# The first step of a two-wave iteration, written out wave after wave on each engine

## Chip, cores and metric

The program runs on 8 cores of one Trainium2 chip. Each core takes 8 of the 64 graphs and no core talks to another. The metric is the device time of the slowest core in microseconds, as the median of several runs.

## The reference, cut to what matters

```python
x = x + gnn(layernorm(x), adj)          # gnn: for r in 1..4, mask(adj == r) x, times weight[r], summed; plus bias
h = layernorm(x)
for _ in range(30):                     # "step"
    h = h + 0.01 * tanh(h)
    h = h * sigmoid(h)                  # silu
    h = layernorm(h, ln_w, ln_b)        # over the last axis, eps 1e-5
    h = h @ W.T + b
x = x + h
```

x has the shape (64, 128, 128): 64 graphs, 128 nodes, 128 channels, all float32. The constants ln_w and ln_b are folded into W and b: a step multiplies by a centred, scaled W (w_eff), multiplies each row by its reciprocal standard deviation (the root) and adds a bias row (b_row).

## The kernel before

A core holds all its data on chip. Its 8 graphs (g) are 4 duos (j, two graphs of 128x128 side by side, so 128x256), and the duos are 2 waves (w) of two: wave 0 is duos 0 and 1 (graphs 0 to 3), wave 1 duos 2 and 3 (graphs 4 to 7). The engines are programmed by hand, each with its own list of instructions in a fixed order; semaphores tie them together. Nothing reorders them but the text of the program.

Stage one (to about 21 us) is the graph layer: statistics and root of x, the masks, sums over neighbours on PE (`gather`, L598), the four weights (`weigh`, L610), then on DVE `add_gnn(j)` (L501), `x1_stats(j)` (L403), the three root steps of `root_step(1, w, k)` (L421, L428, L432) and `first_h(j)` (L511), two instructions a duo, which leaves the first H. DVE also makes b_raw (L532) and b_row (L536) from the weights.

Stage two is 30 steps. One step of a duo passes these operations, in this order:
- ACT `tanh(i, j)` (L368): T from H.
- H + T: for duos 1 and 2 on DVE (`add_tanh`, L546, into U), for duos 0 and 3 on PE as two products with the identity (`h_plus_tanh`, L660 for H and L664 for T, into PSUM).
- ACT `silu(i, j)` (L373): G from that sum.
- DVE `g_stats(i, j)` (L403): mean and variance of G. With both duos of a wave there, `root_step(n, w, 0)`, `(n, w, 1)`, `(n, w, 2)` (L421, L428, L432, three dependent instructions for all four graphs of the wave) give the root.
- PE `turn(i, j)` (L669): two transposes of G; ACT `copy_gt(i, j)` (L377) copies them out of PSUM.
- PE `product(i, g)` (L675): one product a graph with w_eff, two records each in the profile.
- The result, H of the next step: for graphs 0, 1, 2, 4, 6, 7 on DVE (`result`, L562, times the root plus b_row); for graphs 3 and 5 on ACT (`scaled_result`, L385, times the root, into V) and then on POOL (`add_bias`, L309).

In the kernel before all 30 steps have the same order on each engine. On ACT: four tanh, four silu, four copies, the scaled results of graphs 3 and 5. On DVE: two adds, statistics of duos 0, 1, 2, root step 0 of wave 0, statistics of duo 3, the other root steps of the two waves by turns with the result of graph 0 ahead of wave 1's last, then five results. On PE: the sums of duos 0 and 3, all turns, all eight products. In step 0 alone, between H's product and tanh's product of duo 0, PE has `warm_up(10)` (L616), ten products of zeros that nobody reads; other such products stand at the program's start. POOL makes x1b, which the last step adds to the result, one duo in each of steps 0 to 3, each behind that step's silu of duo 0 (`with_b_raw`).

Of the kernel before, what the change touches and what calls it, by code (L numbers as in the profile page):

```python
# [28 lines left out]
ALU = mybir.AluOpType  # L29
ACT = mybir.ActivationFunctionType  # L30
AX = mybir.AxisListType

CORES = 8
P = 128
R = 4
STEPS = 30
# [3 lines left out]
DUOS = GRAPHS // DUO  # L40
WAVES = 2
PER_WAVE = DUOS // WAVES
# [9 lines left out]
HSCALE = 100.0  # L52
# [39 lines left out]
WARM_AT_START = 17  # L92
WARM_AFTER_LOAD = 3
WARM_PER_MASK = (1, 1, 3)
WARM_BEFORE_STEPS = 10


BY_ACT = (3, 5)
# [9 lines left out]
def build(nc, x, adj_t, gw, vectors, fw, out):  # L108
    ctx = ExitStack()
    with ctx:  # L110
# [156 lines left out]
        @block.gpsimd  # L267
        def _(pool):
            nc.gpsimd.memset(ident[:], 0.0).then_inc(zeroed, 1)
            nc.gpsimd.memset(factors[:], 0.0).then_inc(zeroed, 1)  # L270
            nc.gpsimd.memset(coefs[:], 0.0).then_inc(zeroed, 1)
            pool.wait_ge(zeroed, 3)
            nc.gpsimd.affine_select(out=ident[:], in_=ident[:], compare_op=ALU.not_equal, fill=1.0, base=0,
                                    pattern=[[-1, P]], channel_multiplier=1).then_inc(ident_ready, 1)

            for w in range(WAVES):
                nc.gpsimd.memset(blocks(factors[:, w])[:, :, ONE_AT], 1.0)
            for i, factor in enumerate(ROOT_FACTORS):
# [12 lines left out]
            for j in range(PER_WAVE):  # L291
                with_bias(j)
            pool.wait_ge(hi_ready[3], 1)
            nc.gpsimd.tensor_tensor(fw_w[:], fw_sb[:], lnw_row, ALU.mult).then_inc(fw_scaled, 1)
            nc.gpsimd.tensor_tensor(fw_b[:], fw_sb[:], lnb_row, ALU.mult).then_inc(fw_scaled, 1)
            for j in range(PER_WAVE, DUOS):
                with_bias(j)

            def with_b_raw(j):
                pool.wait_ge(x1_ready[j], 1)  # L300
                pool.wait_ge(silu_ready[0], j + 1)
                nc.gpsimd.tensor_tensor(x1b[:, j], x1[:, j], b_raw[:].unsqueeze(1).to_broadcast([P, DUO, P]),
                                        ALU.add).then_inc(x1b_ready[j], 1)

            def add_bias(i, g):
                j, e = divmod(g, DUO)
                final = i == STEPS - 1
                pool.wait_ge(scaled[g], i + 1)
                nc.gpsimd.tensor_tensor((o_sb if final else H)[:, j, e], V[:, j, e],  # L309
                                        x1b[:, j, e] if final else b_row[:], ALU.add).then_inc(biased[g], 1)  # L310

            pool.wait_ge(b_raw_ready, 1)
            pool.wait_ge(b_row_ready, 1)
            for i in range(STEPS):
                if i < DUOS:
                    with_b_raw(i)
                for g in BY_ACT:
                    add_bias(i, g)
# [3 lines left out]
        def _(act):  # L322
# [61 lines left out]
                act.wait_ge(root_op[w], root_ops(FIRST_STEP + i))  # L384
                nc.scalar.activation(V[:, j, e], result_ps(g), ACT.Copy, scale=root_of(g)).then_inc(scaled[g], 1)  # L385

            for i in range(STEPS):
                for stage in (tanh, silu, copy_gt):
                    for j in range(DUOS):
                        stage(i, j)  # L390
                for g in BY_ACT:
                    scaled_result(i, g)
# [3 lines left out]
        def _(dve):  # L396
# [38 lines left out]
            def root_steps(n, w, first, last):  # L435
                for k in range(first, last + 1):
                    root_step(n, w, k)
# [84 lines left out]
            root_step(1, 0, 1)
            nc.vector.reduce_sum(b_sum[:], fw_b[:], AX.X)
            root_step(1, 0, 2)
            dve.wait_ge(w_mean_step, 1)
            ts(w_mean[:], w_mean[:], 1.0 / P, None, ALU.mult).then_inc(w_mean_step, 1)
            dve.wait_ge(w_mean_step, 2)
            ts(w_cent[:], fw_w[:], w_mean[:, 0:1], HSCALE, ALU.subtract, ALU.mult).then_inc(w_cent_ready, 1)
            first_h(0)
            first_h(1)  # L530
            dve.wait_ge(w_turned, 1)
            tt(b_raw[:], bt_ps, fb_row, ALU.add).then_inc(b_raw_ready, 1)  # L532
            add_gnn(2)
            x1_stats(2)
            dve.wait_ge(b_raw_ready, 1)
            ts(b_row[:], b_raw[:], HSCALE, None, ALU.mult).then_inc(b_row_ready, 1)  # L536
            add_gnn(3)
            x1_stats(3)
            root_steps(1, 1, 0, 2)
            first_h(2)  # L540
            first_h(3)


            def add_tanh(i, j):
                dve.wait_ge(tanh_ready[j], i + 1)
                tt(U[:, j], H[:, j], T[:, j], ALU.add).then_inc(sum_ready[j], 1)  # L546
# [19 lines left out]

            LAST_OF_DUO = (1, 2, 4, 6)

            for i in range(STEPS):
                n = FIRST_STEP + i  # L570
                for j in SUM_BY_DVE:
                    add_tanh(i, j)
                g_stats(i, 0)
                g_stats(i, 1)
                g_stats(i, 2)
                root_step(n, 0, 0)
                g_stats(i, 3)

                for k in range(ROOT_OPS - 1):
# [9 lines left out]
        def _(pe):  # L589
# [24 lines left out]
            def warm_up(n):  # L614
                for _ in range(n):
                    nc.tensor.matmul(warm_ps, zeros[:], zeros[:], start=True, stop=True)  # L616
# [38 lines left out]
            def h_plus_tanh(i, j):  # L655

                pe.wait_ge(h_ready[j], i + 1)
                if i > 0:
                    pe.wait_ge(gt_ready[j], i)
                nc.tensor.matmul(u_ps[j], ident[:], H[:, j], start=True, stop=False)  # L660
                if i == 0 and j == 0:
                    warm_up(WARM_BEFORE_STEPS)
                pe.wait_ge(tanh_ready[j], i + 1)
                nc.tensor.matmul(u_ps[j], ident[:], T[:, j], start=False, stop=True).then_inc(sum_ready[j], 1)  # L664

            def turn(i, j):
                pe.wait_ge(silu_ready[j], i + 1)
                for e in range(DUO):
                    last = nc.tensor.transpose(gt_ps[j][:, e], G[:, j, e], ident[:])  # L669
                last.then_inc(turned[j], 1)  # L670

            def product(i, g):
                j, e = divmod(g, DUO)
                pe.wait_ge(gt_ready[j], i + 1)
                nc.tensor.matmul(result_ps(g), g_t[:, j, e], w_eff[:], start=True, stop=True).then_inc(product_ready[g], 1)  # L675

            for i in range(STEPS):
                for j in SUM_BY_PE:
                    h_plus_tanh(i, j)
                for j in range(DUOS):  # L680
                    turn(i, j)
                for g in PRODUCTS:
                    product(i, g)
# [36 lines left out]
```

## Time and profile before

| | us |
|---|---|
| median of 3 runs (lowest, highest) | 169.54 (168.65, 169.65) |
| the profiled execution's own time | 169.42 |
| its span, slowest core (6) | 167.4 |
| spans of all cores | 166.2 to 167.4 |

The span is from the first to the last instruction of a core. The profile names engines: PE is TensorE's products, PEld its weight loads, DVE VectorE, ACT ScalarE, POOL GpSimd. In a row of a timeline stand the start in us from the span's start, the time from the first start to the last end of the instructions merged in it, the engine, the line of the program, the operation, what it writes and reads, their count, and in brackets how long the engine was idle ahead of it and what ended that. The rows shown are of the slowest core.

### The profile page before, as it was taken

Reading aid. Unit: us, or ns where it says so; the run is one execution under the profiler, and the core shown is the slowest. Engines: PE = TensorE matmul, PEld = TensorE weight load, DVE = VectorE, ACT = ScalarE, POOL = GpSimd, SP = SyncE. Lnnn points to the kernel's source line nnn. Section 1 sums busy time; section 2 is a strip of 40 time slices with the busy share of each in tenths; the row PEclk is TensorE's granted clock in tenths of the full one; section 3 lists DMA queues with packets and bytes.
Section 4 is the critical chain, followed back from the end, with each engine's and each line's share of the span. In section 5 each row is a group of like instructions: output and inputs, shape, how many; then the busy total and the mean of one; then the engine's idle time right before and its main releaser. Section 6 shows DMA issues by size and latency. Waiting matters only on the chain.

```text
span 167.4 us, 3795 instructions; the slowest of 8 cores (166.2 to 167.4 us)
## 1 busy us (share of the span) xinstructions
PE 162.9 (97%) x1112; PEld 142.4 (85%) x1112; DVE 151.9 (91%) x601; ACT 140.5 (84%) x442; POOL 36.1 (22%) x100
## 2 busy tenths in 40 slices
PE   7999999999999999999999999999999999999991
PEld 7968988988888888898888888898888788898881
DVE  1399899999999999999999999999999999999993
ACT  4096549999999999999999999999999899999990
POOL 4035112333112222221112222222111222222112
PEclk9999999999999999999999999999999999999998
DMA  6700000000000000000000000000000000000003
GB/s 112 268 11 4 2 0 0 2 4 2 0 2 4 0 0 2 6 0 0 0 4 0 2 2 0 4 0 0 0 6 0 2 0 4 2 0 0 0 4 125
DMA packets 1604, 2.40 MB, mean 14 GB/s; under 512 B 176, under 2 KB 816, under 8 KB 1584
## 3 DMA queue, kind: packets, MB, share of 16 engines
q1 hardware_dynamic: 1152, 1.64, 2.8%
q10 hardware_dynamic: 432, 0.52, 1.7%
q8 instruction: 9, 0.15, 0.3%
q14 instruction: 11, 0.09, 0.2%
HBM read 1.64 MB, written 0.52 MB: 13 GB/s over the span
## 4 chain that ended last, share of the span: by engine, by line
DVE 45%; ACT 29%; PE 12%; issue 11%; ACTq 0%; DVEq 0%
DVE st L403 26%; ACT T L368 19%; DVE root L432 9%; ACT V L385 5%; PE ps L616 5%; ACT G L373 5%; PE ps L610 4%; DVE factors L421 4%; DVE factors L428 3%; PE ps L598 2%; DVE H L562 2%; DVE H L511 1%; DVE o_sb L562 1%; ACTq L384 0%; DVE x L501 0%
## 5 line engine op out<-in xcount | busy, mean ns | idle before, releaser
L675 PE MATMUL ps<-w_eff,g_t 128*128 128x128 f32 x480 | 64.4, 287 | 0.0
L675 PEld LDWEIGHTS ps<-w_eff,g_t 128*128 128x128 f32 x480 | 59.0, 190 | 1.9
L562 DVE SCALAR_TENSOR_TENSOR H<-ps,root,b_row 128x128 f32<-128x128 f32 x174 | 50.3, 346 | 0.8
L403 DVE BATCH_NORM_STATS2 st<-G 128x6 f32<-128x256 f32 x120 | 45.2, 423 | 4.2 <-ACT G L373 0.2
L309 POOL TENSOR_TENSOR H<-V,b_row 128x128 f32<-128x128 f32 x58 | 26.4, 454 | 101.9 <-ACT V L385 101.9
L368 ACT ACTIVATE T<-H 128x256 f32<-128x256 f32 x120 | 43.1, 407 | 4.1 <-DVE H L511 3.3
L664 PE MATMUL ps<-T,ident 128*128 128x256 f32 x120 | 37.5, 394 | 0.1
L660 PE MATMUL ps<-H,ident 128*128 128x256 f32 x120 | 35.9, 381 | 0.0
L377 ACT COPY g_t<-ps 128x256 f32<-128x256 f32 x120 | 35.9, 396 | 0.0
L669 PE MATMUL ps<-ident,G 128*128 128x128 f32 x240 | 32.3, 277 | 0.0
L669 PEld LDWEIGHTS ps<-ident,G 128*128 128x128 f32 x240 | 27.6, 140 | 4.7
L385 ACT ACTIVATE V<-ps,root 128x128 f32<-128x128 f32 x60 | 22.0, 367 | 10.1 <-DVE root L432 8.6
L664 PEld LDWEIGHTS ps<-T,ident 128*128 128x128 f32 x120 | 20.2, 189 | 7.6 <-ACT T L368 6.0
L546 DVE TENSOR_TENSOR U<-H,T 128x256 f32<-128x256 f32 x60 | 22.6, 418 | 0.2 <-ACT T L368 0.2
L373 ACT ACTIVATE G<-ps 128x256 f32<-128x256 f32 x60 | 22.4, 374 | 0.0
L660 PEld LDWEIGHTS ps<-H,ident 128*128 128x128 f32 x120 | 18.4, 190 | 3.8 <-DVE H L511 0.3
L373 ACT ACTIVATE G<-U 128x256 f32<-128x256 f32 x60 | 21.3, 405 | 0.0
L432 DVE TENSOR_TENSOR_SCAN root<-factors,coefs 128x64 f32<-128x64 f32 x64 | 18.3, 286 | 0.0
L616 PE MATMUL ps<-zeros 128*128 128x128 f32 x70 | 11.0, 327 | 1.1 <-DVE zeros L399 1.1
L616 PEld LDWEIGHTS ps<-zeros 128*128 128x128 f32 x70 | 10.6, 236 | 1.3 <-DVE zeros L399 1.1
L421 DVE TENSOR_SCALAR factors<-st 128x16 f32<-128x16 f32 x64 | 11.0, 172 | 0.2
L428 DVE TENSOR_SCALAR factors<-factors 128x40 int32<-128x40 int32 x64 | 11.1, 173 | 0.0
(46 smaller groups left out, 60.1 us busy)
## 6 DMA issues: line engine op xcount, KB each, us to landing
out<-o_sb SPq DMA_DIRECT2D x2, 256.0 KB, 2.3
x_in<-in_x SPq DMA_DIRECT2D x2, 128.0 KB, 3.7
adj_in<-in_adj ACTq DMA_DIRECT2D x2, 128.0 KB, 4.4
x_in<-in_x SPq DMA_DIRECT2D x1, 256.0 KB, 6.3
adj_in<-in_adj ACTq DMA_DIRECT2D x1, 256.0 KB, 6.8
gw_sb<-in_L_gnn_weight SPq DMA_DIRECT2D x1, 256.0 KB, 7.0
rows<-in_vectors SPq DMA_DIRECT2D x1, 256.0 KB, 5.8
fw_sb<-in_L_ffn_W SPq DMA_DIRECT2D x1, 64.0 KB, 6.9
```

Of the source, the lines that this page charges most:

```text
L368: nc.scalar.activation(T[:, j], H[:, j], ACT.Tanh, scale=1.0 / HSCALE).then_inc(tanh_ready[j], 1)
L373: nc.scalar.activation(G[:, j], source, ACT.Silu, scale=1.0 / HSCALE).then_inc(silu_ready[j], 1)
L377: nc.scalar.copy(g_t[:, j], gt_ps[j]).then_inc(gt_ready[j], 1)
L385: nc.scalar.activation(V[:, j, e], result_ps(g), ACT.Copy, scale=root_of(g)).then_inc(scaled[g], 1)
L403: nc.vector.bn_stats(st[:, j], src[:, j].rearrange("p g c -> p c g")).then_inc(stats_ready[j // PER_WAVE], 1)
L432: nc.vector.tensor_tensor_scan(root[:, w], factors[:, w], coefs[:, factor_of(n)], 0.0, ALU.mult, ALU.add).then_inc(root_op[w], 1)
L562: done = stt(out=(o_sb if final else H)[:, j, e], in0=result_ps(g), scalar=root_of(g), in1=x1b[:, j, e] if final else b_row[:], op0=ALU.mu ...
L616: nc.tensor.matmul(warm_ps, zeros[:], zeros[:], start=True, stop=True)
L660: nc.tensor.matmul(u_ps[j], ident[:], H[:, j], start=True, stop=False)
L664: nc.tensor.matmul(u_ps[j], ident[:], T[:, j], start=False, stop=True).then_inc(sum_ready[j], 1)
L669: last = nc.tensor.transpose(gt_ps[j][:, e], G[:, j, e], ident[:])
L675: nc.tensor.matmul(result_ps(g), g_t[:, j, e], w_eff[:], start=True, stop=True).then_inc(product_ready[g], 1)
```

## The change

Step 0 is taken out of the loops of ACT, DVE and PE and written out by itself; the loops run from step 1. In step 0:
- ACT does tanh, silu and the copies of wave 0 first, then tanh of wave 1, silu of duo 2, the scaled result of graph 3, silu of duo 3, the copies of wave 1, the scaled result of graph 5.
- DVE adds tanh of duo 1 ahead of `add_gnn(3)`. It does the statistics of G of duo 0 between the first and second of `root_step(1, 1, k)`, the root of x1 in wave 1, and those of duo 1 ahead of `first_h(2)`. Wave 0's root in step 0 stands between and behind the two halves of wave 1's first H. The results of graphs 0, 1 and 2 come ahead of the statistics of wave 1.
- PE turns wave 0 and multiplies graphs 0, 1, 3, 2 ahead of duo 3's sum; two products of zeros are left of ten, and they stand behind wave 0's turns.
- POOL's x1b of duo 0 waits for silu of duo 2 instead of duo 0.

```diff
-WARM_BEFORE_STEPS = 10
+WARM_BEFORE_STEPS = 2
...
-                pool.wait_ge(silu_ready[0], j + 1)
+                pool.wait_ge(silu_ready[2 if j == 0 else 0], j + 1)
...
-            for i in range(STEPS):
+            for j in range(PER_WAVE):
+                tanh(0, j)
+            for j in range(PER_WAVE):
+                silu(0, j)
+            for j in range(PER_WAVE):
+                copy_gt(0, j)
+            for j in range(PER_WAVE, DUOS):
+                tanh(0, j)
+            silu(0, 2)
+            scaled_result(0, BY_ACT[0])
+            silu(0, 3)
+            for j in range(PER_WAVE, DUOS):
+                copy_gt(0, j)
+            scaled_result(0, BY_ACT[1])
+
+            for i in range(1, STEPS):
...
+            add_tanh(0, 1)
             add_gnn(3)
             x1_stats(3)
-            root_steps(1, 1, 0, 2)
+            root_step(1, 1, 0)
+            g_stats(0, 0)
+            root_step(1, 1, 1)
+            root_step(1, 1, 2)
+            g_stats(0, 1)
             first_h(2)
+            root_step(FIRST_STEP, 0, 0)
             first_h(3)
...
+            n = FIRST_STEP
+            root_step(n, 0, 1)
+            root_step(n, 0, 2)
+            add_tanh(0, 2)
+            for g in (0, 1, 2):
+                result(0, g)
+            g_stats(0, 2)
+            g_stats(0, 3)
+            root_steps(n, 1, 0, 2)
+            for g in (4, 7, 6):
+                result(0, g)
+
+            for i in range(1, STEPS):
...
-                if i == 0 and j == 0:
-                    warm_up(WARM_BEFORE_STEPS)
...
-            for i in range(STEPS):
+            h_plus_tanh(0, 0)
+            for j in range(PER_WAVE):
+                turn(0, j)
+            warm_up(WARM_BEFORE_STEPS)
+            for g in (0, 1, 3, 2):
+                product(0, g)
+            h_plus_tanh(0, 3)
+            for j in range(PER_WAVE, DUOS):
+                turn(0, j)
+            for g in (5, 4, 7, 6):
+                product(0, g)
+
+            for i in range(1, STEPS):
```

The new text shifts the line numbers. DVE, from wave 1's root of x1 into step 0, before (the first three rows are that root, the next is the first H of duos 2 and 3):

```order
L421 TENSOR_SCALAR factors<-st 128x4x4
L428 TENSOR_SCALAR factors<-factors 128x4x5x2
L432 SCALAR_TENSOR_TENSOR root<-factors,coefs 128x64
L511 TENSOR_SCALAR H<-x,st,root 128x128 x4
L546 TENSOR_TENSOR U<-H,T 128x256 x2
L403 BN_STATS st<-G 128x6 x3
L421 TENSOR_SCALAR factors<-st 128x4x4
L403 BN_STATS st<-G 128x6
L428 TENSOR_SCALAR factors<-factors 128x4x5x2
L421 TENSOR_SCALAR factors<-st 128x4x4
L432 SCALAR_TENSOR_TENSOR root<-factors,coefs 128x64
L428 TENSOR_SCALAR factors<-factors 128x4x5x2
```

The same engine in the changed kernel, from the same root step on (L436, L443, L447 are the three root steps, L418 statistics, L526 the first H, L531 the add of tanh, L547 results):

```order
L436 TENSOR_SCALAR factors<-st 128x4x4
L418 BN_STATS st<-G 128x6
L443 TENSOR_SCALAR factors<-factors 128x4x5x2
L447 SCALAR_TENSOR_TENSOR root<-factors,coefs 128x64
L418 BN_STATS st<-G 128x6
L526 TENSOR_SCALAR H<-x,st,root 128x128 x2
L436 TENSOR_SCALAR factors<-st 128x4x4
L526 TENSOR_SCALAR H<-x,st,root 128x128 x2
L443 TENSOR_SCALAR factors<-factors 128x4x5x2
L447 SCALAR_TENSOR_TENSOR root<-factors,coefs 128x64
L531 TENSOR_TENSOR U<-H,T 128x256
L547 SCALAR_TENSOR_TENSOR H<-ps,root,b_row 128x128 x3
```

Two rows of statistics of G have moved into wave 1's root of x1 and ahead of its H; wave 0's root of step 0 has moved between and behind the two H rows; three results now stand ahead of the statistics of duos 2 and 3, where one stood ahead of wave 1's last root step.

ACT in step 0 before, up to tanh of step 1 (the second L385 of the pair is graph 5):

```order
L368 ACTIVATE T<-H 128x256 x4
L373 ACTIVATE G<-ps 128x256
L373 ACTIVATE G<-U 128x256 x2
L373 ACTIVATE G<-ps 128x256
L377 COPY g_t<-ps 128x256 x4
L385 ACTIVATE V<-ps,root 128x128 x2
L368 ACTIVATE T<-H 128x256 x4
```

ACT in step 0 of the changed kernel, up to the same tanh:

```order
L368 ACTIVATE T<-H 128x256 x2
L373 ACTIVATE G<-ps 128x256
L373 ACTIVATE G<-U 128x256
L377 COPY g_t<-ps 128x256 x2
L368 ACTIVATE T<-H 128x256 x2
L373 ACTIVATE G<-U 128x256
L385 ACTIVATE V<-ps,root 128x128
L373 ACTIVATE G<-ps 128x256
L377 COPY g_t<-ps 128x256 x2
L385 ACTIVATE V<-ps,root 128x128
L368 ACTIVATE T<-H 128x256 x4
```

The silus and copies of wave 0 have moved ahead of wave 1's tanh, and graph 3's scaled result between the silus of wave 1. Graph 5's is still the last ahead of tanh of step 1.

## Rows read from the trace of the kernel before

**Rows 1.** Windows, step 1: length; busy of PE, PEld, DVE, ACT, POOL; PEclk; DMA
```profile
27.47:32.15 4.68, 4.68 (x34) 4.09 (x33) 4.50 (x19) 4.33 (x15) 1.64 (x3) 1.00 0.00 0
```

**Rows 2.** Chain that ended last: start, length, what
```profile
31.52 0.29 DVE root L432
...
31.89 0.29 ACT V L385
```

**Rows 3.** Timeline of DVE: start, length, engine, line, out<-in, count, idle before
```profile
20.98 0.42 DVE L501 TENSOR_TENSOR x<-ps,xg 128x256 f32<-128x256 f32 x1 [0.36 <-PE ps L610]
...
21.90 0.18 DVE L421 TENSOR_SCALAR factors<-st 128x16 f32<-128x16 f32 x1
22.12 0.18 DVE L428 TENSOR_SCALAR factors<-factors 128x40 int32<-128x40 int32 x1
22.34 0.29 DVE L432 TENSOR_TENSOR_SCAN root<-factors,coefs 128x64 f32<-128x64 f32 x1
22.67 1.12 DVE L511 TENSOR_SCALAR H<-x,st,root 128x128 f32<-128x128 f32 x4
23.70 0.76 DVE L546 TENSOR_TENSOR U<-H,T 128x256 f32<-128x256 f32 x2
24.54 1.10 DVE L403 BATCH_NORM_STATS2 st<-G 128x6 f32<-128x256 f32 x3
25.55 0.16 DVE L421 TENSOR_SCALAR factors<-st 128x16 f32<-128x16 f32 x1
25.62 0.43 DVE L403 BATCH_NORM_STATS2 st<-G 128x6 f32<-128x256 f32 x1
...
26.16 0.29 DVE L432 TENSOR_TENSOR_SCAN root<-factors,coefs 128x64 f32<-128x64 f32 x1
26.37 0.16 DVE L428 TENSOR_SCALAR factors<-factors 128x40 int32<-128x40 int32 x1
...
26.83 0.28 DVE L432 TENSOR_TENSOR_SCAN root<-factors,coefs 128x64 f32<-128x64 f32 x1
27.03 1.38 DVE L562 SCALAR_TENSOR_TENSOR H<-ps,root,b_row 128x128 f32<-128x128 f32 x5
```

**Rows 4.** Timeline of ACT
```profile
19.29 0.73 ACT L368 ACTIVATE T<-H 128x256 f32<-128x256 f32 x2
23.30 0.93 ACT L368 ACTIVATE T<-H 128x256 f32<-128x256 f32 x2 [3.29 <-DVE H L511]
24.14 0.36 ACT L373 ACTIVATE G<-ps 128x256 f32<-128x256 f32 x1
24.40 0.71 ACT L373 ACTIVATE G<-U 128x256 f32<-128x256 f32 x2
25.02 0.38 ACT L373 ACTIVATE G<-ps 128x256 f32<-128x256 f32 x1
25.30 1.20 ACT L377 COPY g_t<-ps 128x256 f32<-128x256 f32 x4
...
27.20 0.37 ACT L385 ACTIVATE V<-ps,root 128x128 f32<-128x128 f32 x1 [0.28 <-DVE root L432]
27.47 1.14 ACT L368 ACTIVATE T<-H 128x256 f32<-128x256 f32 x3
```

**Rows 5.** Timeline of PE
```profile
20.71 0.60 PE L660 MATMUL ps<-H,ident 128*128 128x256 f32 x2
21.14 2.39 PE L616 MATMUL ps<-zeros 128*128 128x128 f32 x20
23.38 0.60 PE L664 MATMUL ps<-T,ident 128*128 128x256 f32 x2
...
25.73 2.15 PE L675 MATMUL ps<-w_eff,g_t 128*128 128x128 f32 x16
```

**Rows 6.** Warm-up products, 3 to 5 us, then 5.5 to 9: min/median/max ns
```profile
L616 PE MATMUL ps<-zeros x11: 421/421/421, 2.7 to 4.8; 128*128 128x128 f32 x11
...
L616 PE MATMUL ps<-zeros x27: 274/275/421, 5.3 to 8.9; 128*128 128x128 f32 x27
```

More of the change, by code:

```diff
@@ L512, in first_h, with add_tanh, g_stats, result @@
                 last.then_inc(h_ready[j], 1)
+            def add_tanh(i, j):
+                dve.wait_ge(tanh_ready[j], i + 1)
+                tt(U[:, j], H[:, j], T[:, j], ALU.add).then_inc(sum_ready[j], 1)
+            def g_stats(i, j):
+                dve.wait_ge(silu_ready[j], i + 1)
+                statistics(j, G)
+            def result(i, g):
+                j, e = divmod(g, DUO)
+                final = i == STEPS - 1
+                dve.wait_ge(product_ready[g], i + 1)
+                wait_root(FIRST_STEP + i, j // PER_WAVE)
+                if i == 0:
+                    dve.wait_ge(b_row_ready, 1)
+                if final:
+                    dve.wait_ge(x1b_ready[j], 1)
+                done = stt(out=(o_sb if final else H)[:, j, e], in0=result_ps(g), scalar=root_of(g),
+                           in1=x1b[:, j, e] if final else b_row[:], op0=ALU.mult, op1=ALU.add)
+                if g in LAST_OF_DUO:
+                    done.then_inc((o_ready if final else h_ready)[j], 1)
+            LAST_OF_DUO = (1, 2, 4, 6)
             add_gnn(0)
@@ L536, in _ @@
             ts(b_row[:], b_raw[:], HSCALE, None, ALU.mult).then_inc(b_row_ready, 1)
+            add_tanh(0, 1)
             add_gnn(3)
             x1_stats(3)
-            root_steps(1, 1, 0, 2)
+            root_step(1, 1, 0)
[3 more added lines that the diff above has]
+            g_stats(0, 1)
             first_h(2)
+            root_step(FIRST_STEP, 0, 0)
             first_h(3)
-            def add_tanh(i, j):
-                dve.wait_ge(tanh_ready[j], i + 1)
-                tt(U[:, j], H[:, j], T[:, j], ALU.add).then_inc(sum_ready[j], 1)
-            def g_stats(i, j):
-                dve.wait_ge(silu_ready[j], i + 1)
-                statistics(j, G)
-            def result(i, g):
-                j, e = divmod(g, DUO)
-                final = i == STEPS - 1
-                dve.wait_ge(product_ready[g], i + 1)
-                wait_root(FIRST_STEP + i, j // PER_WAVE)
-                if i == 0:
-                    dve.wait_ge(b_row_ready, 1)
-                if final:
-                    dve.wait_ge(x1b_ready[j], 1)
-                done = stt(out=(o_sb if final else H)[:, j, e], in0=result_ps(g), scalar=root_of(g),
-                           in1=x1b[:, j, e] if final else b_row[:], op0=ALU.mult, op1=ALU.add)
-                if g in LAST_OF_DUO:
-                    done.then_inc((o_ready if final else h_ready)[j], 1)
-            LAST_OF_DUO = (1, 2, 4, 6)
-            for i in range(STEPS):
+            n = FIRST_STEP
[10 more added lines that the diff above has]
+            for i in range(1, STEPS):
                 n = FIRST_STEP + i
@@ L675, in product @@
                 nc.tensor.matmul(result_ps(g), g_t[:, j, e], w_eff[:], start=True, stop=True).then_inc(product_ready[g], 1)
-            for i in range(STEPS):
+            h_plus_tanh(0, 0)
[10 more added lines that the diff above has]
+            for i in range(1, STEPS):
                 for j in SUM_BY_PE:
```

## Prediction

> **What bounds the kernel now.** I read the stages first [rows 1]: in a step of the second stage every main engine is nearly full (DVE 4.50 of 4.68 us, ACT 4.33), so an edit is worth what it does to the order of the chain, not to an idle engine. Then the chain of waits [rows 2]: in step 1 the root of the second wave (`root_step(n, 1, 2)`, 31.52) releases the scaled result of graph 5 on ACT (31.89). In step 0 the same pair stands at 26.83 and 27.20, and tanh of the next step starts 0.27 later, at 27.47 [rows 3, 4]. 31.89 less 27.20 is 4.69 us: a loop from graph 5's scaled result, over four tanh, the silus, the statistics and the second wave's root, back to it. The change touches step 0 only; step 1 begins for ACT right behind graph 5's scaled result, in both programs. So one number decides: **when graph 5's scaled result starts in step 0**, 27.20 in the kernel before. The 29 steps behind it and the stores are the same instructions.
>
> What goes ahead of it: DVE is idle for 0.36 us until 20.98, when PE has the last graph's sum [rows 3]; ACT is idle for 3.29 us until 23.30, when the second wave's first H is there [rows 4]; PE fills with ten warm-up products (20 records) from 21.14 until tanh's product at 23.38 [rows 5]. That idle time of ACT and PE is what the change puts to use.
>
> **The change part by part.** Times are from the span's start. What an instruction holds its engine for, when the next one doesn't depend on it, is less than its duration: statistics 0.34 (three from 24.54, the next row at 25.55), H 0.26 (four from 22.67 to 23.70), U 0.34 (two in 0.76, one 0.42), a result 0.26 (five in 1.38), the scan 0.21 (26.16 to 26.37), the factors between independent work 0.07 (25.55 to 25.62); in a dependent row a root step takes 0.22 (21.90 to 22.34 is two), and the scan 0.33 to its reader (22.34 to 22.67) [rows 3]. On ACT: silu from PSUM 0.26, silu from U 0.31 (two from 24.40 to 25.02), a scaled result 0.27, a copy 0.27 (four in 1.20, one 0.396) [rows 4]. A waiting instruction starts 0.03 to 0.04 behind the end of what it waits for (silu ends 24.50, statistics 24.54).
>
> 1. `add_tanh(0, 1)` moved ahead of `add_gnn(3)`: 0.34 us at about 20.55, its tanh being done at 20.02 (19.29 and 0.73 [rows 4]). It lies in the 0.36 of idle time: cost 0, and 0.34 of DVE work leaves the later stretch.
>
> 2. Warm-up of 10 becomes 2, behind the turns. H's product for duo 0 starts at 20.71; tanh's can follow at 21.14, where the warm-ups now start. It takes 0.60 [rows 5], so silu(0, 0) starts at 21.83 and ends 22.19 (0.36), instead of 24.14 to 24.50. silu(0, 1) from U, done at 20.97, follows at 22.09 to 22.49. That is 2.3 us early, in ACT's idle time.
>
> 3. DVE from 21.90, where both orders still agree (`root_step(1, 1, 0)`). Statistics of duo 0 now stand between it and the next root step, and wait for silu: 22.23. Behind them on DVE stands the second wave's own root, for which its H, tanh and all that follows wait. So: root step 22.57 (before: 22.12), scan 22.79 (22.34), statistics of duo 1 at 23.00 (silu is done at 22.49, no wait), H of duo 2 at 23.34 and 23.60 (22.67 and 22.93), factors of the first wave's root 23.85, H of duo 3 at 23.92 and 24.18, root step 24.44, scan 24.66, U of duo 2 at 24.87, results of graphs 0, 1, 2 at 25.21, 25.47, 25.73, statistics of duo 2 at 25.99, of duo 3 not before 26.33.
>
> 4. ACT's second wave: tanh of duo 2 at 23.97, of duo 3 at 24.55 (H ends 24.52) to 24.96 (before 23.82, the second of the two from 23.30, ended at 24.23). silu(0, 2) waits for U, which DVE queued behind two root steps: 25.29 and 0.03 gives 25.32; scaled result of graph 3 at 25.63; silu(0, 3) at 25.90 (its PE sum, 0.75 behind tanh as before, 24.98 against 24.23, is there at 25.71), end 26.28. Statistics of duo 3 thus start at 26.33, where ACT and DVE come out together.
>
> 5. The second wave's root is now three dependent steps with nothing between: 26.33 and 0.43 and 0.03 is 26.79, then 27.01, scan 27.23. The scaled result follows the scan by 0.37 (26.83 to 27.20): **27.60 against 27.20, 0.40 us later.** Other inputs don't decide: duo 2 is copied by about 26.85, and the product for graph 5 takes about 0.41 (two records 0.12 apart, 0.287 long) to 27.3 [rows 5]. Duo 3's turn takes about 0.4, copy 0.4, four products at 0.25 each with gaps of 0.1 [rows 4, 5]: the last is done at about 28.1, result 6 at 28.5, and tanh of duo 3 in step 1 is due at about 28.9 (28.51 and 0.40). Not late.
>
> Why an order that uses idle engines loses 0.40: before, graph 0 was the one result ahead of the second wave's scan, now there are three, +0.52. The add that went forward gives back 0.34, the old wait of statistics for silu (24.38 to 24.54) 0.16; the new wait costs 0.11. The rest, 0.27, is root steps: in step 0 the two waves' steps lay between each other and beside statistics; now the second wave's are a dependent row (statistics to scan 0.90, of which statistics alone would hold 0.34), which costs 0.39 more, and 0.12 of it comes back where statistics fill the second wave's earlier root. The first wave's H is ready 1.5 us early (25.81, result 1's end, against 27.37) but its tanh in step 1 is written behind graph 5's scaled result on ACT, so that nobody takes it.
>
> POOL's x1b for duo 0 now waits for silu of duo 2, at 25.7. Its reader is the last step, and the add for graph 3 behind it on POOL is read by tanh(1, 1) at about 28.2: cost 0, and some tenths if POOL were slow by more than a microsecond. SP's queue and all DMAs stay as they were.
>
> **Sum.** The profiled execution took 169.42 us; 169.42 and 0.40 is 169.82, taken as 169.8. (It lies 0.12 below the median of the three runs, 169.54.) Bounds: below, if every wait of the new order vanished (0.11 at silu, 0.10 at silu(0, 2), the root steps at 0.07 instead of 0.22, four times 0.15), 0.8 less, so a gain of 0.4: 169.0. Above, each of the four hand-overs PE to ACT to DVE in items 2 to 5 late by 0.15: 170.4, and half of that again in step 1, 170.7. About 1% (1.7 us) is what a measurement of this kernel can tell from no change.
>
> **The clock.** Eight warm-up products go, and between 21.74 (tanh's product done) and about 23.4 (first product) PE has four turns and two warm-ups; later gaps are below 0.7 us. The granted clock (PEclk) is 1.00 in the step shown [rows 1], the 2.4 GHz level. What the lower level costs shows at the start: the same zero product took 421 ns up to 4.8 us, 275 ns later [rows 6], and eleven from 2.7 to 4.8 us are 0.21 apart against 0.12 (20 in 2.39 [rows 5]). Sixteen products and eight turns at 0.21, and eight 256-wide ones at twice their 0.22, are 8.5 us against the step's 4.69: 3.8 us more for each step at 1.2 GHz. I take it that the clock holds, since PE is occupied for some two thirds of 20.7 to 28.1.
> The Trainium skill (TensorE: Matmul & The Clock Gate, Part 1: The HAM clock gate) says that the throttled state is the default and that activity of the array releases it; by that rule taking warm-ups away can cost the full rate. What it would make of the time is the rival C below; this trace shows no fall inside the steps, so it neither bears out nor excludes it for a thinner stretch.
>
> **Rivals.**
> A, forecast, 169.8: the 0.40 of the second wave's late root is carried unchanged through 29 steps. Chance 0.70.
> B, the new order pays: waits close up and graph 5's scaled result comes at 26.8 to 27.2. 169.0 to 169.4. For it: ACT and PE take 2.3 us of work into idle time. Against: DVE's row from 22.23 to 27.23 has hardly a hole, and two more results stand in it. Chance 0.17.
> C, the other side, slower by over 1%: the clock falls to 1.2 GHz in the thinned stretch and comes back during step 0 or 1. With two thirds of a step at the low level it is 0.4 and 2.5: 172.3. It decides from a third of a step on (1.3 of 3.8 us). For it: the eight warm-ups. Against: gaps are short. Chance 0.05.
> D, a larger delay: silu(0, 0) or the turns come late because PE's order puts duo 3's sum behind the first wave's products; every tenth there goes through DVE's queue. 170.4. Chance 0.06.
> E, the change reaches what it offers: step 1's tanh starts on the early H, 1.6 us sooner, 167.8. It would need ACT to pass graph 5's scaled result, which is ahead of it in ACT's order. Chance 0.02.
>
> **How the numbers follow.** Forecast 169.8. The range reaches over A, B and most of D with a tenth or two for the spread of the runs (168.65 to 169.65 before): 169.0 to 170.8; C, E and tails are left out. Faster by over 1% (below 167.8): E and little else, 0.02. Slower by over 1% (above 171.2): C and the tail of D, 0.07. Within: 0.91.
>
> **What would show it.** Right: silu(0, 0) near 21.8; statistics of G at 22.2 ahead of the second root step; H of duo 2 near 23.3; graph 5's scaled result near 27.6, followed by a period of 4.68 to 4.69; clock 1.00. Wrong: the scaled result at or before 27.2 (B), a clock below 1 or products of 421 ns in step 0 (C), first tanh of step 1 before the scaled result (E), or a step period other than 4.69.

## Result and the profile after

The changed kernel takes 169.86 us (median of 20 runs) against 169.52 for the kernel before (20 runs). Each kernel has an execution far above the others (188.81 and 186.53 us), in which the chip ran in a slower state, and the ratio is formed without them: 1.0028, 95% interval 1.0015 to 1.0041 (the two medians alone give 1.0020). The change makes the kernel 0.25 to 0.7 us slower, a difference that many repeated runs resolve and that is far within 1%. The profiled execution took 169.13 us, its spans are 166.5 to 167.2 us; it is the lowest of the 20, and its slowest core reached `add_gnn(3)` at 20.25 instead of 20.98 [rows 3], so the two profiled executions can't be set against each other as wholes.

The graph layer ahead of the change ends at another instant from core to core and run to run, so the best measure of the change is a distance inside one core: **D, from the start of `add_gnn(3)` on DVE to the start of graph 5's scaled result on ACT in step 0**. Before it is 27.20 less 20.98, 6.22 us [rows 3, 4]. DVE in the changed kernel, on its slowest core (3), from `add_gnn(3)` into step 0's results (start, time, engine, line, what, count):

```profile
20.25 0.42 DVE L516 TENSOR_TENSOR x<-ps,xg 128x256 f32<-128x256 f32 x1
...
21.17 0.18 DVE L436 TENSOR_SCALAR factors<-st 128x16 f32<-128x16 f32 x1
21.46 0.43 DVE L418 BATCH_NORM_STATS2 st<-G 128x6 f32<-128x256 f32 x1
21.81 0.17 DVE L443 TENSOR_SCALAR factors<-factors 128x40 int32<-128x40 int32 x1
22.01 0.29 DVE L447 TENSOR_TENSOR_SCAN root<-factors,coefs 128x64 f32<-128x64 f32 x1
22.22 0.41 DVE L418 BATCH_NORM_STATS2 st<-G 128x6 f32<-128x256 f32 x1
22.54 0.59 DVE L526 TENSOR_SCALAR H<-x,st,root 128x128 f32<-128x128 f32 x2
...
24.05 0.40 DVE L531 TENSOR_TENSOR U<-H,T 128x256 f32<-128x256 f32 x1
24.37 0.86 DVE L547 SCALAR_TENSOR_TENSOR H<-ps,root,b_row 128x128 f32<-128x128 f32 x3
25.15 0.75 DVE L418 BATCH_NORM_STATS2 st<-G 128x6 f32<-128x256 f32 x2
25.93 0.31 DVE L436 TENSOR_SCALAR factors<-st 128x16 f32<-128x16 f32 x1
26.28 0.18 DVE L443 TENSOR_SCALAR factors<-factors 128x40 int32<-128x40 int32 x1
26.50 0.29 DVE L447 TENSOR_TENSOR_SCAN root<-factors,coefs 128x64 f32<-128x64 f32 x1
26.88 0.87 DVE L547 SCALAR_TENSOR_TENSOR H<-ps,root,b_row 128x128 f32<-128x128 f32 x3
```

ACT there, up to tanh of step 1:

```profile
21.04 0.38 ACT L373 ACTIVATE G<-ps 128x256 f32<-128x256 f32 x1 [1.76 <-PE ps L694]
...
21.95 0.68 ACT L377 COPY g_t<-ps 128x256 f32<-128x256 f32 x2 [0.22 <-PE ps L699]
23.16 0.42 ACT L368 ACTIVATE T<-H 128x256 f32<-128x256 f32 x1 [0.53 <-DVE H L526]
23.75 0.42 ACT L368 ACTIVATE T<-H 128x256 f32<-128x256 f32 x1 [0.17 <-DVE H L526]
24.49 0.42 ACT L373 ACTIVATE G<-U 128x256 f32<-128x256 f32 x1 [0.32 <-DVE U L531]
24.81 0.35 ACT L385 ACTIVATE V<-ps,root 128x128 f32<-128x128 f32 x1
25.06 0.37 ACT L373 ACTIVATE G<-ps 128x256 f32<-128x256 f32 x1
...
26.88 0.37 ACT L385 ACTIVATE V<-ps,root 128x128 f32<-128x128 f32 x1 [0.55 <-DVE root L447]
27.15 1.45 ACT L368 ACTIVATE T<-H 128x256 f32<-128x256 f32 x4
```

D is now 26.88 less 20.25, 6.63: **0.41 us longer**. Over all eight cores of the two profiles D is 6.22 or 6.23 before and 6.63 to 6.65 now. Silu of duo 0 starts 0.79 behind `add_gnn(3)` instead of 3.16. But H of duo 2 starts at 2.29 (22.54) instead of 1.69, since its root waits behind statistics of duo 0 (21.46, themselves 0.29 behind the row at 21.17) and H behind those of duo 1. Tanh of duo 3 is at 3.50 instead of 2.84, silu of duo 3 at 4.81 (25.06) instead of 4.04. The scaled result of step 1 comes 4.69 after that of step 0, as before, and so to the end: that of the last step stands 142.34 to 142.51 behind `add_gnn(3)` before and 142.73 to 142.90 now.

One row wasn't foreseen. The first root step of the second wave (25.93) took 0.31 us and its follower starts 0.35 behind it; before, the first step of such a dependent row takes 0.18 with 0.22 to the follower (21.90 and 22.12 [rows 3]). POOL at that time:

```profile
25.07 0.72 POOL L302 TENSOR_TENSOR x1b<-x,b_raw 128x256 f32<-128x256 f32 x1 [8.53 <-ACT G L373]
25.75 0.45 POOL L309 TENSOR_TENSOR H<-V,b_row 128x128 f32<-128x128 f32 x1
```

Its add for graph 3 stood behind x1b and ran from 25.75 to 26.20; DVE's step ended at 26.24.

Windows of the changed kernel across step 0 (length, busy of PE, PEld, DVE, ACT and POOL with their counts, granted clock, DMA):

```profile
20.00:22.00 2.00, 1.52 (x10) 0.97 (x9) 1.74 (x6) 0.73 (x3) 0.00 (x0) 1.00 0.00 0
22.00:24.00 2.00, 1.79 (x15) 1.60 (x14) 1.96 (x9) 1.30 (x4) 0.00 (x0) 1.00 0.00 0
24.00:26.00 2.00, 1.87 (x9) 0.91 (x9) 1.97 (x8) 1.52 (x6) 0.93 (x2) 1.00 0.00 0
26.00:28.00 2.00, 1.92 (x12) 1.49 (x13) 1.70 (x7) 1.43 (x5) 0.66 (x2) 1.00 0.00 0
```

PE had real gaps in the first window (1.52 of 2 us) and the granted clock stayed 1.00, the 2.4 GHz level, with eight zero products fewer. The recorded clock alone doesn't settle it: in the kernel before it also reads 1.00 from 2.7 to 4.8 us, where the zero products took 421 ns [rows 6]. The length of the products does: from 20 to 32 us those of 128x128 have a median of 275 ns and the turns of 273, as in the kernel before, and none takes 421.

### The profile page after: what moved, and what is told of

Its sections match the earlier page's. It is cut to its first block, busy times and chain, and to the rows that moved or that the text cites. A ratio compares the mean times of both kernels' runs of the same rounds, so it can differ in the third digit from the quotient of the medians.

```text
span 167.2 us, 3763 instructions; the slowest of 8 cores (166.5 to 167.2 us)
## 1 busy us (share of the span) xinstructions
PE 161.7 (97%) x1096; PEld 139.8 (84%) x1096; DVE 152.2 (91%) x601; ACT 141.0 (84%) x442; POOL 36.1 (22%) x100
## 4 chain that ended last, share of the span: by engine, by line
DVE 45%; ACT 29%; PE 12%; issue 11%; ACTq 0%; DVEq 0%
DVE st L418 26%; ACT T L368 19%; DVE root L447 9%; ACT G L373 5%; ACT V L385 5%; PE ps L648 5%; PE ps L642 4%; DVE factors L436 4%; DVE factors L443 3%; DVE H L547 2%; PE ps L630 2%; DVE H L526 1%; DVE o_sb L547 1%; ACTq L384 0%; PE ps L694 0%
## 5 line engine op out<-in xcount | busy, mean ns | idle before, releaser
L547 DVE SCALAR_TENSOR_TENSOR H<-ps,root,b_row 128x128 f32<-128x128 f32 x174 | 50.3, 345 | 0.9
L418 DVE BATCH_NORM_STATS2 st<-G 128x6 f32<-128x256 f32 x120 | 45.3, 423 | 4.2 <-ACT G L373 0.2
L699 PE MATMUL ps<-ident,G 128*128 128x128 f32 x240 | 32.8, 278 | 0.6 <-ACT G L373 0.5
L385 ACT ACTIVATE V<-ps,root 128x128 f32<-128x128 f32 x60 | 22.0, 367 | 10.2 <-DVE root L447 8.8
L531 DVE TENSOR_TENSOR U<-H,T 128x256 f32<-128x256 f32 x60 | 22.8, 417 | 0.3 <-ACT T L368 0.2
L447 DVE TENSOR_TENSOR_SCAN root<-factors,coefs 128x64 f32<-128x64 f32 x64 | 18.3, 285 | 0.1
L436 DVE TENSOR_SCALAR factors<-st 128x16 f32<-128x16 f32 x64 | 11.1, 173 | 0.2
L443 DVE TENSOR_SCALAR factors<-factors 128x40 int32<-128x40 int32 x64 | 11.0, 172 | 0.0
L648 PE MATMUL ps<-zeros 128*128 128x128 f32 x54 | 8.5, 323 | 1.1 <-DVE zeros L414 1.1
L648 PEld LDWEIGHTS ps<-zeros 128*128 128x128 f32 x54 | 8.0, 230 | 1.3 <-DVE zeros L414 1.1
```

The source lines that it names most:

```text
L418: nc.vector.bn_stats(st[:, j], src[:, j].rearrange("p g c -> p c g")).then_inc(stats_ready[j // PER_WAVE], 1)
L447: nc.vector.tensor_tensor_scan(root[:, w], factors[:, w], coefs[:, factor_of(n)], 0.0, ALU.mult, ALU.add).then_inc(root_op[w], 1)
L547: done = stt(out=(o_sb if final else H)[:, j, e], in0=result_ps(g), scalar=root_of(g), in1=x1b[:, j, e] if final else b_row[:], op0=ALU.mu ...
```

## Experiments

Each is read by D, and by D1, the same distance to graph 5's scaled result of step 1. The cores of one profile agree within 0.02 us. The kernels marked "one run" were run once, so they have no ratio.

| kernel | D | D1 | ratio to before (95%) |
|---|---|---|---|
| before | 6.22 | 10.91 | |
| changed | 6.64 | 11.32 | 1.0028 (1.0015 to 1.0041) |
| e1, two results back | 6.64 | 11.32 | 1.0035 (1.0019 to 1.0050) |
| e2, x1b later | 6.51 | 11.19 | 1.0016 (1.0003 to 1.0029) |
| e3, no warm-up | 6.64 | 11.32 | 1.0026 (1.0009 to 1.0044) |
| e4, tanh ahead | 6.64 | 11.32 | 1.0023 (1.0006 to 1.0040) |
| e5, statistics behind H | 6.98 | 11.66 | one run |
| e6, before with 2 warm-ups | 6.22 | 10.90 | one run |
| e7, add early | 6.72 | 11.41 | one run |
| e8, second wave first | 6.38 | 11.07 | 1.0015 (1.0000 to 1.0029) |
| e9, e8 with the bias late | 6.13 | 10.81 | 0.9996 (0.9987 to 1.0004) |
| e10, e9 with the root first | 5.79 | 10.65 | 0.9993 (0.9975 to 1.0010) |
| e11, x1b first | 6.90 | 11.58 | one run |

**Are the two extra results in DVE's queue the cost?**

```diff
             add_tanh(0, 2)
-            for g in (0, 1, 2):
-                result(0, g)
+            result(0, 0)
             g_stats(0, 2)
             g_stats(0, 3)
             root_steps(n, 1, 0, 2)
-            for g in (4, 7, 6):
+            for g in (1, 2, 4, 7, 6):
```

> The changed kernel with one edit: on DVE in step 0 the results of graphs 1 and 2 go back behind the second wave's root, where they were before; all else as in the changed kernel. D is the time from the start of add_gnn(3) on DVE to the start of graph 5's scaled result on ACT in step 0: 6.22 us before, 6.63 in the changed kernel. Theory Q (the prediction's accounting: two results stand in DVE's queue, 0.52 us): D falls to about 6.1 and the time to 0.999 of before or below. Rival S: statistics of duo 3 wait for silu(0, 3), which comes when H of duo 3 and its PE sum allow it, and DVE's results only fill that wait; then the statistics start where they did (5.2 behind add_gnn(3)), D stays at 6.5 to 6.65, and the time at about 1.003 of before.

D did not move. DVE of this kernel, core 2:

```profile
25.07 0.34 DVE L547 SCALAR_TENSOR_TENSOR H<-ps,root,b_row 128x128 f32<-128x128 f32 x1
25.63 0.96 DVE L418 BATCH_NORM_STATS2 st<-G 128x6 f32<-128x256 f32 x2 [0.22 <-ACT G L373]
26.63 0.32 DVE L436 TENSOR_SCALAR factors<-st 128x16 f32<-128x16 f32 x1
```

DVE is now idle for 0.22 us ahead of the statistics of duo 2, and the two statistics take 0.96 us instead of 0.75, so that another 0.21 lies between them. Those of duo 3 and the root step are where they were (5.22 and 5.69 behind `add_gnn(3)`, which is at 20.94 here, for 5.23 and 5.68). The rival holds: the results had filled waits for the silus of duos 2 and 3. Taking 0.52 us of work off DVE's row gave nothing, and the accounting by queue length in the prediction falls.

**Does POOL hold the root step?**

```diff
-                pool.wait_ge(silu_ready[2 if j == 0 else 0], j + 1)
+                pool.wait_ge(silu_ready[0], j + 2)
...
-                if i < DUOS:
-                    with_b_raw(i)
+                if 1 <= i <= DUOS:
+                    with_b_raw(i - 1)
```

> The changed kernel with POOL's four x1b made in steps 1 to 4 instead of 0 to 3, so that POOL has nothing ahead of the bias of graph 3 in step 0. In the changed kernel the first root step of the second wave (DVE, factors from st) took 0.31 us on all cores instead of 0.16 to 0.18 and its follower starts 0.35 behind it instead of 0.22; POOL's add for graph 3 (0.45 us) runs at that time. Theory P (POOL in the way of DVE): with the add 0.5 us earlier the root step takes 0.18 and D falls by 0.13 to 6.50. Rival (it is the place of the instruction, not POOL): still 0.31, D 6.63. The time moves by under 0.1% either way.

DVE of e2, core 2, then POOL's add for graph 3:

```profile
26.06 0.75 DVE L418 BATCH_NORM_STATS2 st<-G 128x6 f32<-128x256 f32 x2
26.85 0.18 DVE L436 TENSOR_SCALAR factors<-st 128x16 f32<-128x16 f32 x1
27.06 0.19 DVE L443 TENSOR_SCALAR factors<-factors 128x40 int32<-128x40 int32 x1
```

```profile
26.24 0.45 POOL L309 TENSOR_TENSOR H<-V,b_row 128x128 f32<-128x128 f32 x1 [9.01 <-ACT V L385]
```

POOL's add is over (26.69) before the root step begins (26.85), and that takes 0.18 with 0.21 to its follower. D fell by 0.13 to 6.51. This is shown for D; the intervals of the times (1.0003 to 1.0029 here, 1.0015 to 1.0041 for the changed kernel) overlap.

**The clock.** Edit: `WARM_BEFORE_STEPS` from 2 to 0 in the changed kernel, and from 10 to 2 in the kernel before.

> The changed kernel without its last two warm-up products before the first product of step 0 (2 becomes 0). The clock rival: zero products were what held the clock; a fall shows as a granted clock below 1 or products of 421 ns in steps 0 and 1 and a time over 1.01 of before. My theory: they do nothing there; clock 1.00, D 6.63, products of graphs 0 to 3 0.4 us earlier with nobody waiting for them, time 1.003 of before.

> The kernel before with two warm-up products instead of ten between H's and tanh's product of duo 0. The clock rival: a granted clock below 1 or 421 ns products in step 0 and D above 6.5. My theory: PE waits instead of multiplying zeros; silu(0, 0) stays behind the second wave's tanh on ACT; D 6.22 and the span as before.

D is 6.64 and 6.22, as without the edits. In e3 PE was busy for 1.53, 1.70, 1.78 and 1.92 of 2 us from 20 to 28 us. In e6 it stood idle for 1.65 us in one piece, against at most 0.47 in step 0 of the changed kernel (core 3); its row on core 0 and the window from 22 to 24 us on core 6:

```profile
23.31 0.70 PE L660 MATMUL ps<-H,ident 128*128 128x256 f32 x2 [1.65 <-DVE H L511]
```

```profile
22.00:24.00 2.00, 0.35 (x2) 0.16 (x2) 1.90 (x8) 0.59 (x2) 0.00 (x0) 1.00 0.00 0
```

In both the granted clock is 1.00 and the median product of 128x128 from 20 to 32 us takes 275 ns, as without the edits. So the changed kernel needs none of its zero products there, and the kernel before can do without eight of its ten.

**Can step 1 begin on the early H?** The first wave's H is ready long before anyone reads it.

```diff
+            tanh(1, 0)
+            tanh(1, 1)
             scaled_result(0, BY_ACT[1])
```

> The changed kernel with tanh of duos 0 and 1 of step 1 ahead of graph 5's scaled result on ACT, so that the first wave's early H is taken at once. Theory O (only ACT's written order keeps the gain from coming out): ACT was idle 0.55 us ahead of that scaled result, step 1 comes 0.4 to 0.6 us sooner, the scaled results of graph 5 in steps 0 and 1 are 4.1 to 4.3 apart instead of 4.69, and the time falls below before, 0.999 or less. Rival B (the path scaled result of graph 5, POOL's bias, tanh of duo 2 closes the loop by itself: 0.37, 0.45, hand-overs, so tanh of duo 2 at about 0.9 to 1.0 behind the scaled result as now): 4.6 to 4.69 apart, time 1.002 to 1.003 of before.

ACT of e4, core 6:

```profile
27.59 0.72 ACT L368 ACTIVATE T<-H 128x256 f32<-128x256 f32 x2
28.24 0.37 ACT L385 ACTIVATE V<-ps,root 128x128 f32<-128x128 f32 x1
29.23 0.72 ACT L368 ACTIVATE T<-H 128x256 f32<-128x256 f32 x2 [0.62 <-POOL H L309]
29.87 0.36 ACT L373 ACTIVATE G<-ps 128x256 f32<-128x256 f32 x1
```

Both tanh ran in ACT's idle time, and the gain is gone in the next row: tanh of duo 2 waits 0.62 us for POOL's add of graph 5. It starts 0.99 behind graph 5's scaled result; in the kernel before it was 1.00 behind (27.47 and 1.14 less the 0.41 of one tanh is 28.20, against 27.20 [rows 4]). D1 is 11.32 as in the changed kernel. So ACT's order alone doesn't keep the gain in: the path scaled result, POOL, tanh of duo 2 closes the loop by itself.

**Statistics behind H, add still late.**

```diff
-            root_step(1, 1, 0)
-            g_stats(0, 0)
-            root_step(1, 1, 1)
-            root_step(1, 1, 2)
-            g_stats(0, 1)
+            root_steps(1, 1, 0, 2)
             first_h(2)
-            root_step(FIRST_STEP, 0, 0)
             first_h(3)
+            g_stats(0, 0)
+            g_stats(0, 1)
+            root_step(FIRST_STEP, 0, 0)
```

> The changed kernel with one edit on DVE: the statistics of duos 0 and 1 of step 0 stand behind the second wave's first H instead of inside and behind its root, the add of tanh of duo 2 still behind the first wave's three root steps. D as above (before 6.22, changed 6.63). Theory H (the second wave's H, 2.29 behind add_gnn(3) instead of 1.69, sets the end): H comes at 1.69 and D falls to about 6.1 to 6.3. Rival R (what silu(0, 2) waits for, the add queued behind six DVE instructions, takes over, since silu(0, 3) stands behind silu(0, 2) and a scaled result on ACT): the add starts at 4.06 instead of 3.80, silu(0, 3) at about 5.1, D 6.8 to 6.9, later than in the changed kernel although H is 0.6 earlier.

ACT of e5, core 0, then the add on DVE:

```profile
23.26 0.93 ACT L368 ACTIVATE T<-H 128x256 f32<-128x256 f32 x2
25.52 0.42 ACT L373 ACTIVATE G<-U 128x256 f32<-128x256 f32 x1 [1.33 <-DVE U L531]
```

```profile
25.09 0.40 DVE L531 TENSOR_TENSOR U<-H,T 128x256 f32<-128x256 f32 x1
```

H and both tanh are as early as before, and ACT then waits 1.33 us for the add of tanh of duo 2 on DVE. D is 6.98: the rival's direction and place, 0.08 beyond its range. The add started 4.15 behind `add_gnn(3)` (25.09 less 20.94) and not 4.06, and that is what lies beyond the range; the root step was held as in the changed kernel (0.31).

**The add early, statistics as changed.**

```diff
+            add_tanh(0, 2)
             root_step(n, 0, 1)
             root_step(n, 0, 2)
-            add_tanh(0, 2)
```

> The changed kernel with one edit on DVE: the add of tanh of duo 2 ahead of the last two root steps of the first wave instead of behind them. It starts at about 3.38 behind add_gnn(3) instead of 3.80, and silu(0, 2) at 3.83 instead of 4.24. Theory R (this add's place sets D): D falls from 6.63 to 6.3 or less. Rival H (silu(0, 3) waits for its PE sum, which hangs on H and tanh of duo 3): silu(0, 3) stays at 4.8, D 6.60 to 6.65.

Both missed: D rose by 0.08 to 0.09. DVE of e7, core 7 (offsets from 21.07):

```profile
24.46 0.41 DVE L531 TENSOR_TENSOR U<-H,T 128x256 f32<-128x256 f32 x1
...
25.01 0.29 DVE L447 TENSOR_TENSOR_SCAN root<-factors,coefs 128x64 f32<-128x64 f32 x1
25.40 0.87 DVE L547 SCALAR_TENSOR_TENSOR H<-ps,root,b_row 128x128 f32<-128x128 f32 x3
...
26.98 0.18 DVE L436 TENSOR_SCALAR factors<-st 128x16 f32<-128x16 f32 x1
```

Silu of duo 2 came early as expected and that of duo 3 at 4.71. But the add no longer covers the step from scan to results: these now start 0.39 behind the scan instead of 0.53 with an add in it, at 4.33 instead of 4.12, and the statistics and the root step behind them are 0.23 late (5.91 for 5.68). In exchange POOL's add was over in time, the root step takes 0.18 with 0.21 to its follower instead of 0.35, and 0.14 comes back. In the changed kernel DVE's row and ACT's silu reach the statistics of duo 3 together: e1 eased DVE's row alone and gained nothing. e7 is the less pure test, as it eased ACT's side by 0.10 and loaded DVE's by 0.22.

**The second wave first, on all engines.** Of DVE's list the diff shows the new order alone, from the root of x1 on; POOL's edit is that of e2.

```diff
-            for g in (0, 1, 3, 2):
+            for g in (0, 1):
                 product(0, g)
             h_plus_tanh(0, 3)
+            product(0, 3)
+            turn(0, 2)
+            product(0, 2)
+            turn(0, 3)
...
             silu(0, 2)
-            scaled_result(0, BY_ACT[0])
             silu(0, 3)
+            copy_gt(0, 2)
+            scaled_result(0, BY_ACT[0])
+            copy_gt(0, 3)
...
+            root_steps(1, 1, 0, 2)
             first_h(2)
             first_h(3)
+            add_tanh(0, 2)
+            g_stats(0, 0)
+            g_stats(0, 1)
+            root_step(n, 0, 0)
+            g_stats(0, 2)
+            root_step(n, 0, 1)
+            root_step(n, 0, 2)
+            g_stats(0, 3)
+            result(0, 0)
+            root_steps(n, 1, 0, 2)
+            for g in (1, 2, 4, 7, 6):
+                result(0, g)
```

> The changed kernel with the second wave's chain put first everywhere in step 0. DVE: root of x1, both first H, add of tanh of duo 2, then statistics of duos 0 and 1, first root step of wave 0, statistics of duo 2, the other two root steps of wave 0, statistics of duo 3, result 0, wave 1's root, five results. ACT: silu of duo 3 ahead of graph 3's scaled result, and that between the copies of duos 2 and 3. PE: sum of duo 3 ahead of the products of graphs 3 and 2. POOL: x1b in steps 1 to 4. Theory (late H of wave 1 plus dependent root steps explain the 0.41, idle time of ACT and PE is really there to be used): H at 1.69, add at 2.76, silu(0, 3) at 4.0 to 4.2, statistics of duo 3 at 4.6, D 5.9 to 6.1, that is 0.1 to 0.3 us under the kernel before, ratio 0.998 to 0.9995. Rival (D is set by something that neither order moves, POOL or PE): D 6.2 or more, ratio 1.000 or more.

H at 1.69 and silu of duo 3 at 4.04, as worked out, but D 6.38, which is on the rival's side. DVE's first two root steps of the second wave in e8, core 6, and POOL's add for graph 3:

```profile
26.39 0.17 DVE L436 TENSOR_SCALAR factors<-st 128x16 f32<-128x16 f32 x1
26.60 0.43 DVE L443 TENSOR_SCALAR factors<-factors 128x40 int32<-128x40 int32 x1
```

```profile
26.54 0.45 POOL L309 TENSOR_TENSOR H<-V,b_row 128x128 f32<-128x128 f32 x1 [10.56 <-ACT V L385]
```

The second step took 0.43 us and ended at 27.03, 0.04 behind the end of POOL's add (26.99). Next comes the kernel of e8 with POOL's add moved (e9):

```diff
             copy_gt(0, 2)
-            scaled_result(0, BY_ACT[0])
             copy_gt(0, 3)
+            scaled_result(0, BY_ACT[0])
```

> The kernel of e8_h_first with one edit on ACT: graph 3's scaled result behind both copies, so that POOL's add for graph 3 comes some 0.5 us later and beside DVE's results. In e8_h_first D was 6.38, and the second root step of the second wave took 0.43 us instead of 0.17 to 0.18, from 26.60 to 27.03, while POOL's add ran from 26.54 to 26.99. Theory P (a factors step of DVE waits until POOL's add is over): that step takes 0.18, D falls by 0.25 to about 6.1, which is under the kernel before (6.22), ratio 0.9985 to 1.000. Rival (its length comes from elsewhere): 0.43 again, D 6.38.

The second of these steps in e9, core 3:

```profile
26.85 0.18 DVE L443 TENSOR_SCALAR factors<-factors 128x40 int32<-128x40 int32 x1
```

0.18, and D 6.13, 0.09 below the kernel before. The time (0.9996 of before) can't be told from it. Then, on top of e9, more on DVE (e10):

```diff
             root_step(n, 0, 1)
-            root_step(n, 0, 2)
             g_stats(0, 3)
-            result(0, 0)
+            root_step(n, 0, 2)
             root_steps(n, 1, 0, 2)
-            for g in (1, 2, 4, 7, 6):
+            for g in (0, 1, 2, 4, 7, 6):
```

> The kernel of e9_bias_late with two more edits on DVE: statistics of duo 3 ahead of the first wave's scan, and the result of graph 0 behind the second wave's scan, so that the second wave's root is as early as its inputs allow. Theory: statistics of duo 3 at 4.5 instead of 4.74 behind add_gnn(3), the scan 0.2 to 0.4 sooner, D 5.8 to 5.95; six results then follow the scan instead of five, and H of duo 3 is up to 0.3 late for tanh of step 1, so that the scaled result of step 1 lies 4.7 to 5.0 behind that of step 0. Net 0 to 0.3 us under e9_bias_late. Rival: the six results give all of it back, step 1's scaled result of graph 5 at the same distance from add_gnn(3) as in e9_bias_late or later.

D is 5.79, and 4.86 to the next scaled result instead of 4.69. DVE's results and ACT in e10, core 7:

```profile
26.74 1.62 DVE L547 SCALAR_TENSOR_TENSOR H<-ps,root,b_row 128x128 f32<-128x128 f32 x6
```

```profile
26.91 0.37 ACT L385 ACTIVATE V<-ps,root 128x128 f32<-128x128 f32 x1 [0.20 <-DVE root L447]
27.36 1.45 ACT L368 ACTIVATE T<-H 128x256 f32<-128x256 f32 x4
```

Tanh of duo 0 in step 1 starts 0.45 behind the scaled result instead of 0.27, when the first two of the six results (graphs 0 and 1) are there. So of 0.34 us gained, 0.18 go to the sixth result behind the scan, and D1 is 10.65, 0.26 below the kernel before. The time, 169.03 against 169.28 us beside it, has that size too, but its interval holds 1: that this version is faster is shown for the stretch in the profile, not for the whole time.

**The part of the change that was worth making.**

```diff
-                pool.wait_ge(silu_ready[2 if j == 0 else 0], j + 1)
+                pool.wait_ge(silu_ready[0], j + 1)
```

> The changed kernel with one edit undone: x1b of duo 0 on POOL waits for silu of duo 0 again, so it runs from about 1.25 to 2.0 behind add_gnn(3), and graph 3's bias in step 0 no longer stands behind it. Theory P (POOL's adds hold DVE's factors steps and H, which read and write SBUF): the second root step of x1 (1.56 in the changed kernel) is held to about 2.0 and all behind it by 0.2 to 0.3, the first root step of the second wave is back at 0.18 (0.12 gained as in e2_x1b_later); D 6.65 to 6.85. Rival (no hold there): D 6.51 as in e2_x1b_later.

DVE of e11, core 0, then POOL's x1b:

```profile
23.07 0.55 DVE L443 TENSOR_SCALAR factors<-factors 128x40 int32<-128x40 int32 x1
...
24.19 0.59 DVE L526 TENSOR_SCALAR H<-x,st,root 128x128 f32<-128x128 f32 x2
```

```profile
22.86 0.73 POOL L302 TENSOR_TENSOR x1b<-x,b_raw 128x256 f32<-128x256 f32 x1 [5.04 <-ACT G L373]
```

The second root step of x1 was held for 0.55 us, to 0.03 behind the end of x1b (23.59), and H of duo 2 starts at 2.68 instead of 2.29: 0.39 late, more than the 0.2 to 0.3 expected. D is 6.90 (6.65 to 6.85 expected), 0.39 over e2, which has the same program but for x1b. The new wait thus keeps 0.26 us (6.90 against 6.64) and loses another 0.13 to the place that it chose.

## Why the prediction was right, and where it was not

- What decides, the start of graph 5's scaled result carried unchanged through the later steps: right. 0.40 was forecast, 0.41 measured, with 4.69 from step 0 to 1. The sum, 169.8, stands against 169.86. That the totals lie so close is partly luck: the sum starts from one execution's 169.42, and 0.40 on the later median of 169.52 would have been 169.92. The step itself was forecast well, by D. The 1% that a measurement was said to be able to tell was far too wide: the interval of the ratio is 0.26% wide.
- Item 1, the add for duo 1 hidden in DVE's idle time: right. On cores 1, 2, 5 and 7 `add_gnn(3)` still waits 0.28 to 0.31 for PE behind the add. On core 3 no idle time is shown, but it starts 0.47 behind the add, which holds DVE for 0.34.
- Item 2, silu of duo 0 at 0.85 behind `add_gnn(3)`: 0.79.
- Item 3, H of duo 2 at 2.36, the add at 3.89: 2.29 and 3.80.
- Item 4, silu of duo 3 at 4.92 and its statistics at 5.35 with ACT and DVE together: 4.81 and 5.23, and together they came (e1).
- Item 5, root steps at 5.81, 6.03 and 6.25: 5.68, 6.03 and 6.25. Here two errors of 0.13 cancel, by luck: the row arrived that much earlier than summed, and POOL's hold took it away.
- **POOL's x1b "cost 0": wrong.** This is the step that failed. Only readers of POOL's results were looked at, not who runs beside it. It costs 0.13 where the change puts it (e2) and would have cost 0.39 where it was (e11).
- **The accounting of the 0.40 by results (0.52), add (0.34), old wait (0.16) and root steps (0.27): wrong as a cause.** e1 took the two results away and D stayed. The schedule's times were right, its explanation by work in DVE's queue was not. The traces give another account, along the second wave: its H is 0.60 late behind the first wave's statistics, tanh of duo 3 0.66, its silu 0.77, of which the statistics of duo 3 feel 0.59 (5.23 for 4.64, which is 25.62 less 20.98 [rows 3]). From those statistics to graph 5's scaled result it is 1.58 before and 1.40 now, POOL's hold included. So the dependent row of root steps, charged with 0.39, is no loss there: it is shorter by 0.18, as two root steps of the first wave and the result of graph 0 no longer stand in it. 0.59 less 0.18 is the 0.41.
- No single edit along that path pays (e5, e7). All together do, once POOL's add is out of the way as well (e9, e10): in e9 silu of duo 3 is back at 4.03 and its statistics at 4.74. That is shown for D and D1; the intervals of both times hold 1.
- Rival B (the order pays, 169.0 to 169.4) is not what this order does, but e9 and e10 show, by D, that idle time of ACT and PE could be used. C, the clock: excluded for this stretch by e3 and e6. Its price of 3.8 us a step took the 421 ns at the start for the lower level, which the recorded clock (1.00 there) doesn't show. E: I held ACT's order alone against it; e4 lifts that order and finds POOL's path behind it. Rival D (a larger delay, 170.4) didn't come.

## What to carry to other kernels

Where an order is written by hand and another wave's work goes into idle time, follow the wave that ends the stage through every queue first, and give the early wave only the holes that are left. Work out times by start-to-start distances, not durations, and test the explanation apart from the sum: here the sum was right and its stated cause was not. For every instruction that moves on POOL, look at what DVE does beside it, not only at who reads the result.

## What the runs showed of the hardware

DVE's small tensor_scalar instructions, which take 0.17 to 0.18 us, were stretched to 0.31, 0.43 and 0.55 us when they began while POOL ran an add between SBUF tiles, and ended 0.03 to 0.04 us behind that add each time (26.24 and 26.20, 27.03 and 26.99, 23.62 and 23.59). Moving POOL's add away restored 0.18 (e2, e9, e11's later step). The statistics that ran beside x1b kept their length: two in 0.75 us from 25.15 in the changed kernel, as in e2 without it. In the profile the hold isn't idle time of DVE but a longer instruction, so DVE shows no wait for POOL.

The Trainium skill (SBUF — State Buffer, Who interferes with whom) states that such a DVE instruction in a 2-port mode and a GpSimd instruction take one shared pair of ports in turn, and that the later one is blocked for the whole of the other. The three pairs of end times agree with that; in which mode the three instructions ran, no run here shows.
